# Forming the inputs of the odd scan steps on GpSimd from an SBUF copy of B, in a decoder layer

**Trace summary.** One profiled execution on the slowest core, in us unless ns is written; L12 is line 12 of the kernel. 1 busy time (PEld: TensorE's weight loads), 2 busy tenths in 40 slices (PEclk: granted clock), 3 DMA queues, 4 the chain that ended last, 5 costly groups with the idle time before them and its releaser, 6 DMA issues. The chain is left out here.

```text
span 1327.8 us, 16178 instructions
## 1 busy us (share of the span) xinstructions
PE 1045.8 (79%) x5469; PEld 574.1 (43%) x5490; DVE 1006.4 (76%) x1006; ACT 746.5 (56%) x1495; POOL 472.7 (36%) x187
## 2 busy tenths in 40 slices
PE   6469887986889799588878967888942278999997
PEld 3135454533445454344555424555421133444443
DVE  2599898567989866798996679889898699544344
ACT  3478686437768754677776267778302143444442
POOL 0035454302555530165454004555565235101010
PEclk9679998997899899889989997999985589999999
DMA  9025554400855460075545206555700510202020
GB/s 305 1 47 109 106 120 94 113 0 16 191 104 103 96 143 2 8 167 105 114 88 127 76 8 147 116 111 104 195 20 32 192 41 0 96 1 95 0 95 32
DMA packets 35241, 116.86 MB, mean 88 GB/s; under 512 B 6352, under 2 KB 7120, under 8 KB 25952
## 3 DMA queue, kind: packets, MB, share of 16 engines
q0 software_dynamic: 9216, 67.11, 25.4%
q1 hardware_dynamic: 25952, 48.80, 10.9%
HBM read 36.21 MB, written 8.39 MB: 34 GB/s over the span
## 5 line engine op out<-in xcount | busy, mean ns | idle before, releaser
L1317 POOL TENSOR_TENSOR ring<-ring,c_sb 128x2048 f32<-128x2048 f32 x44 | 199.5, 4534 | 288.8 <-DVE ring L1097 262.3
L564 PE MATMUL SC<-k_sb,queries 128*128 128x512 f32 (+3 forms) x512 | 189.5, 481 | 25.5 <-ACT queries L806 15.9
L1097 DVE TENSOR_TENSOR_SCAN ring<-dA,ring 128x2048 f32<-128x2048 f32 x44 | 197.1, 4480 | 2.5 <-ACT dA L842 2.5
L842 ACT ACTIVATE dA<-dt,A 128x511 f32<-128x511 f32 x256 | 170.5, 722 | 5.4 <-DVE dA L1178 5.3
L830 ACT ACTIVATE probs<-SC,nmax 128x128 f32<-128x128 f32 (+3 forms) x256 | 132.6, 527 | 42.9 <-DVE nmax L1065 42.7
L604 PE MATMUL AV<-probsT,v_sb 128*64 128x128 f32 x1280 | 103.1, 292 | 60.9 <-DVE heads_out L1079 60.2
L806 ACT ACTIVATE probsT<-TR 128x512 f32<-128x512 f32 (+1 forms) x192 | 100.9, 528 | 70.1 <-PE TR L579 68.6
L1065 DVE TENSOR_REDUCE nmax<-SC 128x2 f32<-128x256 f32 (+3 forms) x128 | 104.3, 815 | 38.2 <-PE SC L566 38.0
L1521 DVE SCALAR_TENSOR_TENSOR hlo<-hid,hscale,hhi 128x512 f16<-128x512 f32 x64 | 68.6, 1080 | 83.8 <-ACT hhi L1580 83.7
L564 PEld LDWEIGHTS SC<-k_sb,queries 128*128 128x128 f32 x512 | 88.6, 208 | 76.1 <-issue 45.4
L579 PE MATMUL TR<-ident,probs 128*128 128x128 f32 x640 | 110.6, 289 | 10.8 <-DVE xs L1049 6.7
(11 more groups left out here) (195 smaller groups left out, 1915.9 us busy)
## 6 DMA issues: line engine op xcount, KB each, us to landing
y<-ring POOLq DMA_DIRECT2D x44, 1024.0 KB, 7.0
y<-padded POOLq DMA_DIRECT2D x20, 1024.0 KB, 7.3
xn<-in_x SPq DMA_DIRECT2D x5, 1024.0 KB, 5.1
zn<-x_scratch SPq DMA_DIRECT2D x5, 1024.0 KB, 7.7
xs<-in_x SPq DMA_DIRECT2D x4, 1024.0 KB, 10.9
queries<-rot SPq DMA_DIRECT2D x64, 64.0 KB, 2.0
x_scratch<-xs SPq DMA_DIRECT2D x4, 1024.0 KB, 5.0
chunk<-in_w_blocks SPq DMA_DIRECT2D x4, 1024.0 KB, 10.0
```

The costliest lines, as they stand in the source:

```text
L564: mm(o[:, e, 0:keys], q_sb[:, g % 2, 2 * a + e, qt * P:(qt + 1) * P], k_sb[:, g, 0:keys], start=True, stop=False)
L842: last = nc.scalar.activation(dA[s % 2][:, m, 1:S], dt[:, m, 1:S], ACT.Exp, scale=A[:, m, s:s + 1])
L1097: V.tensor_tensor_scan(r, dA[s % 2][:, :, :].rearrange("p m l -> p (m l)"), r, 0.0, ALU.mult, ALU.add)\
L1317: G.tensor_tensor(by_rows(ring[s % 3]), by_rows(ring[s % 3]), c_sb[:, s % 2, :].unsqueeze(1).broadcast_to([P, NI, S]), ALU.mult).then_inc( ...
```

**Starting point.**

- median of 3 runs: 1334.79 us (1329.8 to 1340.65)
- profiled execution, its own time: 1329.63 us
- its span: 1327.8 us
- PE busy: 1045.8 us (79%)
- DVE busy: 1006.4 us (76%)
- ACT busy: 746.5 us (56%)
- POOL busy: 472.7 us (36%)
- mean granted clock of TensorE: 0.914

**Task.**

```python
# x: (4, 512, 512), ctx: (4, 512, 256); all fp32
x = x + attention(layernorm(x))       # 16 heads, 4 KV heads, causal, S = 512
x = x + mamba(ctx, z=layernorm(x))    # selective scan, below
x = x + mxfp4_mlp(layernorm(x))       # 512 -> 2048 -> 512, GELU

# the scan, for each batch row: d_inner = 512 channels, d_state = 16
def step(state, inp):                 # over the 512 positions
    d, b, c, u = inp
    dA = exp(d[..., None] * A)
    state = state * dA + (d * u)[..., None] * b[:, None, :]
    y = einsum('bdn,bn->bd', state, c)
    return state, y
```

**Change tried.** For even s nothing changes but the counts of the semaphores. For odd s, TensorE spreads row s of B one unit after the even feed, ScalarE copies it from BC into a new SBUF tile b_sb (which also holds dtlow), and GpSimd forms du * B in the ring buffer, ahead of its own multiplication by C of step s - 1. VectorE's scan of an odd step waits for GpSimd.

```diff
+FED_BY_VECTOR = [(s, 0) for s in range(0, NS, 2)]
...
-            dtlow = sb("dtlow", [RANK, S])
+            b_sb = sb("b_sb", [P, S])
+            dtlow = b_sb[0:RANK, :]
...
-            fed = signal("fed", NS)
+            fed = signal("fed", NS // 2)
+            b_copied = signal("b_copied", NS // 2)
+            pool_fed = signal("pool_fed", NS // 2, credit=True)
...
 # TensorE, turn
-                        if s >= 0 and not scanning:
+                        if s >= 0 and not scanning and s % 2 == 0:
...
+                        if STEP_AT.get(n - 1, (1, 1)) in FED_BY_VECTOR:
+                            pe.wait_ge(*fed(i, STEP_AT[n - 1][0] // 2 + 1))
+                            spread(STEP_AT[n - 1][0] + 1).then_inc(b_spread.sem, 1)
...
                         if scanning:
-                            pe.wait_ge(*fed(i, s + 1))
+                            if s % 2 == 0:
+                                pe.wait_ge(*b_copied(i, s // 2 + 1))
+                            else:
+                                pe.wait_ge(*c_copied(i, s))
                             spread(NS + s).then_inc(c_spread.sem, 1)
...
 # ScalarE
+                def b_copy(i, s):
+                    act.wait_ge(*b_spread(i, s + 1))
+                    act.wait_ge(*(pool_fed(i, s // 2) if s > 1 else pool_fed.before(i, NS // 2)))
+                    copy(b_sb[:, :], BC[:, :]).then_inc(b_copied.sem, 1)
...
+                        if STEP_AT.get(n - 1, (1, 1)) in FED_BY_VECTOR:
+                            b_copy(i, STEP_AT[n - 1][0] + 1)
                         if 2 <= n <= UNITS + 1:
                             probs_evac(i, n - 2)
...
 # VectorE
                 def scan(i, s):
 
                     dve.wait_ge(*decay_ready(i, 2 * s + 2))
-                    dve.wait_ge(*fed(i, s + 1))
+                    if s % 2 == 0:
+                        dve.wait_ge(*fed(i, s // 2 + 1))
+                    else:
+                        dve.wait_ge(*pool_fed(i, s // 2 + 1))
...
                         if s >= 0 and scanning:
                             scan(i, s)
-                        elif s >= 0:
+                        elif s >= 0 and s % 2 == 0:
                             feed(i, s)
...
 # GpSimd
+                def feed(i, s):
+                    if s == 1:
+                        pool.wait_ge(*sp_step(i, 5))
+                    else:
+                        pool.wait_ge(*summed(i, 16 * (s - 2)))
+                    pool.wait_ge(*b_copied(i, s // 2 + 1))
+                    G.tensor_tensor(by_rows(ring[s % 3]), du[:, :, :], b_sb[:, :].unsqueeze(1).broadcast_to([P, NI, S]), ALU.mult)\
+                        .then_inc(pool_fed.sem, 1)
+
                 def turn(i, last_turn):
                     for s in range(NS):
-
+                        if s % 2 == 0:
+                            feed(i, s + 1)
                         pool.wait_ge(*scanned(i, s + 1))
                         pool.wait_ge(*c_copied(i, s + 1))
                         G.tensor_tensor(by_rows(ring[s % 3]), by_rows(ring[s % 3]),
```

More of the change, by code:

```diff
@@ L523, in _ @@
                 quant_load(sp, 1, w_blocks[:, CH:2 * CH])
-                sp.wait_ge(*fed(B - 1, NS))
+                sp.wait_ge(*fed(B - 1, NS // 2))
+                sp.wait_ge(*pool_fed(B - 1, NS // 2))
                 quant_load(sp, 2, w_blocks[:, 2 * CH:3 * CH])
@@ L1304, in _ @@
                 pool.wait_ge(consts, 1)
+                pool_fed.open(pool)
                 def power(var_ready, i, done, width):
```

**Effect.** The kernel now needs 7.9% more time.

| | before | after |
|---|---|---|
| median | 1333.62 us (4 runs) | 1437.56 us (1436.68 to 1438.8, 4 runs) |
| ratio of the fast executions, 95% interval | | 1.0795 (1.0765 to 1.0824) |
| profiled execution | 1329.63 us | 1438.8 us |
| its span | 1327.8 us | 1437.0 us |
| PE, DVE busy | 1045.8, 1006.4 us | 1095.0, 1030.9 us |

The account below looks back on a forecast made before the run. It took VectorE to set the pace in the scan steps, with GpSimd taking turns with its scans. Turns (1.6 us over the pitch) plus 1.5 us, some 3 us in about 29 of 32 pairs, gave 87 us: 1420 us, between 1375 and 1470.

Parts of the forecast that it names:

- Turns per pair: Scan steps: two scans and GpSimd's SBUF multiplications exclude each other; 18.0 us a pair becomes 22.6, 1.6 over the 21.0 pitch.
- Handovers and held-up attention: Scan steps: 1.5 us more a pair for handovers and attention work VectorE cannot reach while waiting for an odd scan.
- VectorE sets the pace there: Scan steps, 10.5 us each: VectorE nearly always busy and the limit; taking away 32 feeds of 2.28 us alone wins up to 73 us.
- rival case: GpSimd's feed falls mostly beside attention work on PSUM; about two thirds of 73 us comes through, 1287 us; faster by over 1%: 0.08.

**Why the prediction was right on the direction and low in size.**

**The main cause.** VectorE's scan has two SBUF operands, and in every trace it and GpSimd's multiplications over SBUF took turns. Moving the odd feeds from VectorE, where they read B from PSUM, to GpSimd, which here reads it from an SBUF copy, gave each pair of steps a third GpSimd instruction that takes turns with the scans. The feed waited out the even scan, the multiplication by C came behind the feed, 4.3 us after the even scan's end in every pair where it had been some 0.2 us, and all 32 odd scans then started into that multiplication. They grew from 149.9 to 240.2 us, by 90 us, where the kernel became 104 us slower (109 us between the two traces). The two are not the same microseconds: VectorE was also spared 73 us of feeds, and its idle time rose by 85 us, 58 of them before the row maxima that wait for TensorE's scores. With every scan replaced by two one-operand reductions of the same length, the kernel with the change took 1338.5 us and the one without it 1339.4 us: without the turns the change costs nothing on balance, as the small gain of the relief and the small cost of the copy about cancel (both below). With GpSimd's feed cut to a quarter of its elements, scans in place, the kernel took 1351.6 us instead of 1437.6.

The turns could be read in the trace of before. A scan that met the last 0.73 us of GpSimd's multiplication took 0.6 us longer, and a GpSimd multiplication that began during a VectorE instruction with two SBUF operands took 6.50 us for 4.5. The Trainium skill, page "SBUF — State Buffer", section "Who interferes with whom", states that a VectorE instruction with two SBUF inputs contends with a GpSimd instruction that reads SBUF, and that `tensor_reduce` on trn2 never contends; the same page's "Summary: rules for kernel authors" states that the second of such a pair to issue fully blocks until the first finishes. The traces agree: 2.39 us of overlap cost a scan 2.3 us, and a feed ran beside reductions in its plain 4.53 us.

**Turns per pair: right.** The prediction summed a pair's two scans and three GpSimd instructions to 22.6 us, over the 21.0 us that lay between one pair and the next before. The pair then took 24.4 us. Such a sum is no sharp limit, though: with the feed cut to a quarter it is 19.1 us, under 21.0, and the kernel was still 21 us slower than before, with the odd scans at 168.6 us for 149.9.

**Handovers and held-up attention: a little too small.** The prediction added 1.5 us a pair, for 3.1 us in all, and counted 29 of 32 pairs: 87 us. Measured were 3.4 us a pair in steps 2 to 13 of one turn, and no pair was spared: in a turn's first and last pair the odd scan took 8.7 us. That is 104 us for 32 pairs, 3.25 us each, and 1437.6 us for 1420, inside the range. The 1.5 us had no row behind them, and what came in their place, 24.4 less 22.6 or 1.8 us, was not taken apart into handovers, copy and clock, so that they fit this closely is in part luck. The way of the copy, which had no price of its own, has a part in it: with an extra spread of B and the copy by ScalarE alone put into it, the kernel before took 1347.6 us, 17 us more.

**VectorE sets the pace there: wrong.** The prediction called VectorE nearly always busy in steps 2 to 13 (it was, for 105 of 115 us) and took that as the limit, so that but for GpSimd the change would win up to 73 us; its rival case, 1287 us, in which two thirds of that come through, rested on the same reading. Cutting the odd feeds on VectorE to a quarter, and nothing else, saved it 43 us of busy time (1006.4 to 963.8) and the time was 1334.8 us, the same as before. With every scan replaced by reductions the same cut was worth 14 us (1339.4 to 1325.6). With the scans in place VectorE spent most of the relief waiting for TensorE's scores: its idle time before the row maxima rose from 38 to 71 us, and the odd scans took 156.0 us for 149.9. A score, its maximum, the exponential and the transposes form a round through three engines, each with its own order; TensorE was busy for 98 of those 115 us itself. So relief of that size did not bring 1287 us near, with the scans in place or without them. The wrong step did not spoil the forecast, as its sum of 1420 us does not use the 73 us.

**Left open.** How the turns become 104 us is not shown to the end. TensorE's mean granted clock fell with the change, from 0.97 to 0.88 in steps 2 to 13 of one turn, with more idle time on that engine (17 of 115 us, then 27 of 134). Its busy time there rose from 98.0 to 107.0 us for the same work, 9 of the 18.7 us by which the stretch grew, and over the whole kernel from 1045.8 to 1095.0 us. By an estimate from these figures the slower clock may carry up to half of the loss. That it fell because of the stalls is likely: with every scan replaced it was 0.93 in the same steps with the change and 0.94 without it. But no run separates the two. Whether a GpSimd feed placed elsewhere in the order would cost less was not tried.

**What to carry to other kernels.**

Before moving work between VectorE and GpSimd, list which instructions of the stage have two SBUF operands on VectorE and sum them with GpSimd's: if that sum comes near the time from one step to the next, treat them as one engine, however idle GpSimd looks (36% busy here). Here the operand in PSUM let VectorE's feed keep its 2.28 us beside a GpSimd multiplication; the feed on GpSimd from an SBUF copy gave that up and needed 4.5 us even with nothing in its way. Look also at what the new instruction pushes back in its engine's program: here it was the multiplication by C, and that is what the odd scans ran into. And an engine busy for nine tenths of a stretch need not set its pace: see what it waits for in the remaining tenth, and try the relief alone by leaving out work, before building anything that moves it.

**What the runs showed of the hardware.**

- Of VectorE's scan and a GpSimd multiplication the one that started later waited for nearly the whole rest of the other. For all 32 GpSimd multiplications that an odd scan met in the changed kernel, the scan took 4.4 us plus the multiplication's remaining time less 0.1 us. A 128x2048 fp32 feed on GpSimd took 7.79 us when it began 0.95 us into a 4.41 us scan, and a scan took 8.7 us when it began just behind a GpSimd multiplication of 4.5 us. A cut feed of 128x512 took 3.35 us when a scan had 2.28 us to go.
- The instruction that started first was not slowed: a GpSimd feed began during each of the 32 even scans, and these took 4.45 us on average with the change and 4.46 us without it; a multiplication that held a scan back took its plain 4.53 us.
- One-operand reductions of 2.28 us over SBUF and a GpSimd multiplication of 4.53 us ran side by side at full speed.
- The recorded duration of such an instruction contained its wait, so VectorE's and GpSimd's busy time grew (1006.4 to 1030.9 us, 472.7 to 710.7 us) where 73 us of work was taken from the one and 145 us added to the other.
